# Attention's first rows in another order, with identity products on TensorE ahead of them

### What is the reference?

```python
def sliding_window_attention(x, w_qkv, w_out):           # 16 heads of 32, window 128
    q, k, v = heads(layernorm(x) @ w_qkv.T)
    # rows go in chunks of 128; a chunk sees itself and the chunk before it
    scores = where(band, q @ k2.T / sqrt(32), -inf)
    return (softmax(scores) @ v2) @ w_out.T

x = x + sliding_window_attention(layernorm(x), ...)
x = x + moe(layernorm(x))
x = x + mamba_block(layernorm(x))
x = x + moe(layernorm(x))
```

### What does the change do?

- GpSimd: the masks' and `fold`'s constants go behind the first power, into a function of their own; the memset of `v` goes ahead of that power; `w_v`'s rounding moves here from ScalarE; the split of `w_out` goes behind the first two products of weights.
- ScalarE: the first four exponentials go ahead of the copy of the first values; `w_v`'s rounding is gone.
- VectorE: the memsets of `xo` and `k_keys` go behind the statistics of tile 0; the second tile's normalisation goes ahead of the subtraction for `w_v`; the wait for the spare rows goes behind the first step.
- The DMA queue: `x` of tile 1 waits for `w_q`; the stores of zeros to the spare rows, the second load of `x`, the gate and the second half of the first expert go behind the loads of tiles 2 and 3.
- TensorE: ten products of the identity ahead of the first transposes, two behind them; 8 instead of 18 unused products behind the first values.

```diff
@@ first_constants: ends behind the memset of att_mask; what followed is a function of its own
+def mask_constants(core, g):
+    nc = core.nc
     for which, own, prev in ((0, 0, None), (1, 0, 1), (2, 1, 0)):
...
@@ sync
-            for par in range(2):
-                sp.dma_start(x[:, par], x_in[par]).then_inc(x_loaded[par], 16)
-            sp.wait_ge(base_made, 1)
-            for rows in spare_rows:
-                sp.dma_start(rows[:, 0:D], xo).then_inc(zeroed, 16)
-            sp.dma_start(xn_rows[ROWS:ROWS + SPARE, D:WIDE], core.zero[:]).then_inc(zeroed, 16)
+            sp.dma_start(x[:, 0], x_in[0]).then_inc(x_loaded[0], 16)
+            sp.wait_ge(w_q_in, 16)
+            sp.dma_start(x[:, 1], x_in[1]).then_inc(x_loaded[1], 16)
             sp.wait_ge(w_v_in, 16)
             sp.dma_start(wo, w_out).then_inc(w_out_in, 16)
-            (second load of x; wait for cleared; load of the gate)
...
+            sp.wait_ge(cleared, 3)
             load_half(0, 0)
-            load_half(0, 1)
...
             load(2, 0)
             load(3, 1)
+            load_half(0, 1)
+            (second load of x; load of the gate)
+            sp.wait_ge(base_made, 2)
+            (the four stores to the spare rows)
@@ gpsimd
             first_constants(core, g)
+            nc.gpsimd.memset(v, 0.0).then_inc(cleared, 1)
             pool.wait_ge(base_made, 1)
             norm_power(0)
-            nc.gpsimd.memset(v, 0.0).then_inc(cleared, 1)
+            mask_constants(core, g)
+            split_rows(0)
             norm_power(1)
-            split_rows(0)
+            pool.wait_ge(w_v_in, 16)
+            nc.gpsimd.tensor_copy(wv_parts[0], wqkv[:, :, 2 * D:3 * D]).then_inc(wv_split, 1)
+            weights_out(0, 0)
+            weights_out(0, 1)
             pool.wait_ge(w_out_in, 16)
             split(wo, wo_parts, wo_split, 0)
-            weights_out(0, 0)
-            weights_out(0, 1)
             step(0, False)
@@ vector
-            nc.vector.memset(core.mhalf[:], -0.5)
-            nc.vector.memset(xo, 0.0).then_inc(base_made, 1)
+            nc.vector.memset(core.mhalf[:], -0.5).then_inc(base_made, 1)
+            nc.vector.memset(core.gate[:], 0.0)
             nc.vector.memset(whole[LAST_I:P, 1, HALF - D:HALF], 0.0).then_inc(cleared, 1)
-            nc.vector.memset(core.gate[:], 0.0)
-            nc.vector.memset(k_keys, 0.0).then_inc(cleared, 1)
             link = Chain(dve, chains[0])
             statistics(link, 0, 0, 0)
+            nc.vector.memset(xo, 0.0).then_inc(base_made, 1)
             normalise(0, 0)
+            nc.vector.memset(k_keys, 0.0).then_inc(cleared, 1)
             statistics(link, 1, 1, 0)
             dve.wait_ge(made, FIRST_MADE)
             pick_mask(0)
+            normalise(1, 1)
             dve.wait_ge(wv_split, 1)
             nc.vector.tensor_tensor(wv_parts[1], wqkv[:, :, 2 * D:3 * D], wv_parts[0], ALU.subtract)\
                 .then_inc(wv_split, 1)
-            normalise(1, 1)
-            dve.wait_ge(zeroed, 16 * len(spare_rows) + 16)
             scores_out(0, 0, 0, 0)
             sums_out(0, 0)
             sums_out(0, 1)
             step(link, 0, 0, 0, first=True)
+            dve.wait_ge(zeroed, 16 * len(spare_rows) + 16)
@@ scalar
             keys_out(0, 0)
-            act.wait_ge(w_v_in, 16)
-            nc.scalar.activation(wv_parts[0], wqkv[:, :, 2 * D:3 * D], ACT.Copy).then_inc(wv_split, 1)
+            exponentials(0, 0)
             new_values_out(0, 0)
-            exponentials(0, 0)
             exponentials(0, 1)
@@ tensor
             pe.wait_ge(made, 2)
+            for _ in range(10):
+                nc.tensor.matmul(pv[:, 0:P], core.ident[:], core.ident[:], start=True, stop=True)
             turn_rows(0)
+            for _ in range(2):
+                nc.tensor.matmul(pv[:, 0:P], core.ident[:], core.ident[:], start=True, stop=True)
             pe.wait_ge(w_q_in, 16)
             queries(0)
...
             new_values(0)
-            for _ in range(18):
+            for _ in range(8):
                 nc.tensor.matmul(pv[:], x_parts[0][:, 0], core.halves[:, 0, 0:D], start=True, stop=True)
             step(0, 0, first=True)
```

More of the change, by code:

```diff
@@ L479, in _ @@
             load(3, 1)
+            load_half(0, 1)
+            for par in range(2):
+                sp.dma_start(xres[:, par], x_in[par]).then_inc(again_loaded[par], 16)
+            sp.dma_start(core.gate[:, 0:KD * EXPERTS].rearrange("p (k e) -> p k e", e=EXPERTS), gate).then_inc(gate_in, 16)
+            sp.wait_ge(base_made, 2)
+            for rows in spare_rows:
+                sp.dma_start(rows[:, 0:D], xo).then_inc(zeroed, 16)
+            sp.dma_start(xn_rows[ROWS:ROWS + SPARE, D:WIDE], core.zero[:]).then_inc(zeroed, 16)
             def step(i, par, ahead=True, again=True):
```

### What does the profiler show before the change?

One profiled execution on the slowest core, in us unless ns is written; L12 is line 12 of the kernel. 1 busy time (PEld: TensorE's weight loads), 2 busy tenths in 40 slices (PEclk: granted clock), 3 DMA queues, 4 the chain that ended last, 5 costly groups with the idle time before them and its releaser, 6 DMA issues. The chain is left out here.

```text
span 1575.0 us, 34753 instructions
## 1 busy us (share of the span) xinstructions
PE 1482.7 (94%) x12072; PEld 1245.4 (79%) x12072; DVE 918.0 (58%) x2274; ACT 756.9 (48%) x1898; POOL 603.6 (38%) x477
## 2 busy tenths in 40 slices
PE   5999999999699999978799999999999779999997
PEld 4888888887489999966577787777877548999996
DVE  3676776676623344325697887978878752333332
ACT  2777777777333243224465455654555233323332
POOL 4565565555333344431234222332233212333442
PEclk9999999999799999999899999999999869999999
DMA  6254654654688997442001111001000138888753
GB/s 222 93 169 179 216 178 166 216 185 168 236 271 283 265 255 221 73 69 91 14 22 35 41 35 35 21 35 52 24 22 22 41 138 276 223 244 248 195 88 41
DMA packets 100999, 212.93 MB, mean 135 GB/s; under 512 B 12288, under 2 KB 12288, under 8 KB 99584
## 3 DMA queue, kind: packets, MB, share of 16 engines
q1 hardware_dynamic: 78960, 161.95, 30.1%
q0 software_dynamic: 17472, 41.22, 12.6%
q10 hardware_dynamic: 4432, 7.91, 1.5%
HBM read 137.26 MB, written 73.80 MB: 134 GB/s over the span
## 5 line engine op out<-in xcount | busy, mean ns | idle before, releaser
L1461 PE MATMUL bank<-ring,halves 128*128 x1872 | 331.8, 326 | 3.5 <-ACT halves L1287 3.5
L1461 PEld LDWEIGHTS bank<-ring,halves 128*128 128x128 f32 x1872 | 302.6, 188 | 11.1 <-issue 4.5
L538 POOL TENSOR_TENSOR arena<-arena 128x1024 f32<-128x1024 f32 x64 | 123.3, 1927 | 133.0 <-DVE arena L619 132.7
L1861 DVE SCALAR_TENSOR_TENSOR arena<-arena 128x256 f32<-128x256 f32 x240 | 128.5, 577 | 19.2 <-ACT arena L2084 16.4
L1757 POOL TENSOR_TENSOR arena<-arena 128x1024 f32<-128x1024 f32 x16 | 31.3, 1959 | 278.5 <-ACT arena L2138 239.5
L873 PE MATMUL bank<-arena 128*128 128x128 f32 x1024 | 125.5, 282 | 3.7 <-ACT arena L755 1.8
L873 PEld LDWEIGHTS bank<-arena 128*128 128x128 f32 x1024 | 119.5, 195 | 10.2 <-ACT arena L755 6.1
L774 ACT ACTIVATE arena<-arena 128x256 f32<-128x256 f32 x256 | 126.4, 499 | 1.1 <-DVE arena L611 1.1
L1266 POOL DMA_INDIRECT mid_rows<-arena,slot_rows x39 | 63.1, 1619 | 142.9 <-issue 98.0
L1258 POOL DMA_INDIRECT arena<-normalised_rows,slot_rows x78 | 78.7, 1009 | 100.4 <-DVE arena L1343 52.0
L1287 ACT ACTIVATE halves<-bank 128x512 fp32r<-128x512 f32 x78 | 46.7, 599 | 143.5 <-PE bank L1444 143.5
(11 more groups left out here) (288 smaller groups left out, 3286.2 us busy)
## 6 DMA issues: line engine op xcount, KB each, us to landing
ring<-expert_halves SPq DMA_DIRECT2D x64, 1088.0 KB
expert_halves<-expert_high SPq DMA_DIRECT2D x16, 1088.0 KB, 8.6
expert_halves<-expert_rest SPq DMA_DIRECT2D x16, 1088.0 KB, 10.8
arena<-in_w_dram SPq DMA_DIRECT2D x8, 1088.0 KB, 6.6
normalised_rows<-arena SPq DMA_DIRECT2D x33, 256.0 KB, 2.0
arena<-in_x_dram SPq DMA_DIRECT2D x32, 256.0 KB, 2.7
arena<-mid_rows SPq DMA_DIRECT2D x32, 256.0 KB, 2.8
w_in_raw<-in_in_w_dram ACTq DMA_DIRECT2D x16, 290.0 KB, 5.2
```

Of the source, the lines that this page charges most:

```text
L538: nc.gpsimd.tensor_tensor(held, held, spread(rinv[:, HG * g:HG * g + HG], 2, 2 * P), ALU.mult)\
L1461: last = nc.tensor.matmul(bank[1 + 2 * par + part][:, 0:INTER], rows_parts[a][:, par, k * P:k * P + P], weights(at, b, (2 * k + part) * IN ...
L1861: last = nc.vector.scalar_tensor_tensor(out=slot[:, j], in0=cin[:, c, k:k + PAIR], scalar=taps[:, c, k:k + 1], in1=slot[:, j], op0=ALU.mul ...
```

### How fast was the old version?

| | |
|---|---|
| time, median of 3 runs | 1578.38 us (1574.46 to 1580.59) |
| profiled execution, own time | 1576.73 us |
| span of that execution | 1575.0 us |
| busy, PE / DVE / ACT / POOL | 1482.7 / 918.0 / 756.9 / 603.6 us |
| granted TensorE clock, mean | 0.971 |

### Faster or slower?

Run time went down by 0.9%.

The changed kernel takes 1563.97 us (median of 4 runs, 1563.26 to 1565.05) against 1578.2 us before (1574.46 to 1580.59): 14.2 us less, ratio 0.991 with a 95% interval of 0.9893 to 0.9927. The profiled executions take 1563.7 and 1576.73 us, 13.0 us apart.

A forecast was written before the change was run, and what follows sets the result against it. The prediction took attention as bound by TensorE (19.89 of 20 us busy) behind a serial road to the first turned probabilities. 12 us gained there, less 2 to 4 given back, net about 9.5: 1569 us, between 1564 and 1576.5.

The forecast's parts named there:

- the right road: Serial road to attention's first turned probabilities, at 38.57 us before: expected near 26 us, 12 us gained.
- Earlier power: Start of the kernel: the power stands behind only the statistics instead of all constants, about 1.7 us earlier.
- Identity products: Ahead of the queries: they should make TensorE quick sooner, saving perhaps 1.5 us.
- `w_v`'s subtraction out of the masking's way: Before the masking: subtraction over by about 19 us, masking starting as the scores end, near 20 us instead of 29.
- Exponentials ahead of the values: On ScalarE after the masking: the first exponentials no longer wait for the values, saving some 3 us more.
- Given back by `w_out`'s split: In the first step: the split on GpSimd delays the third weight product, which comes 2 to 4 us late.
- an earlier first step is kept: Attention, bound by TensorE: an earlier first step lasts to the stage's end, and later stages follow; net about 9.5 us.
- The counter-case: Front and first step: queries and keys both run at 6.60 us, the whole 6.4 us split is waited for; 1579 us.

The follow-up runs named there:

- GpSimd's new order alone: The kernel before with only w_v's rounding moved to GpSimd and w_out's split put behind the first two weight products; 1572.2 us, ratio 0.996.

### Why the prediction named the right road and too small a gain

The main cause of the 14.2 us is that the first probabilities of attention are turned (transposed) 14.66 us earlier, at 23.91 instead of 38.57 us. Of that, 12.2 us are still there when the second tile's first probabilities are turned (47.26 instead of 59.47 us; called the second tile's mark below); a repeat of the changed kernel gave 47.39 us. The prediction named this road, with 12 us at the first turn and 9.5 us kept. Its failed step is the size of the first figure, which came out at 14.7 us: the terms of 1.7, 1.5, about 6 and 3 us that it added up measured 2.2, 3.2, 5.5 and 3.7 us.

- **Earlier power, said 1.7 us.** The power begins at 4.84 instead of 6.36 us, the first transposes at 6.05 instead of 8.27: 2.2 us. The normalisation between them took 0.55 us on VectorE, and 1.16 us before, when GpSimd's memset of `v` ran beside it.
- **Identity products, said perhaps 1.5 us.** This is the term that was mis-sized most. The transposes and the queries together became 3.2 us shorter: 0.43 us on the transposes (1.09 to 0.66) and 2.8 us on the 32 query products (6.60 to 3.81). Without the identity products the transposes took 1.09 us and the queries 5.72 us, and the first turn came 2.6 us later, at 26.48 us; so 2.3 of the 3.2 us are shown to be theirs. The other 0.9 us need not come of the change: with GpSimd's new order alone in the kernel before, where nothing that the queries wait for was changed, they took 5.84 us. TensorE's products became quick 4.3 us into the queries there, and 5.9 us into them in the traced execution of before. The prediction reckoned with about half of what lay between the queries' 6.60 and the keys' 3.81 us, where the queries reached the keys' full rate at once.
- **`w_v`'s subtraction out of the masking's way, said 9 us in sum with the two before.** Masking began at 18.08 instead of 29.03 us, 10.95 us in sum; 5.5 of it lie behind the keys, where about 6 had been reckoned. This is the largest part. With the rounding put back on ScalarE the second tile's mark fell back 5.4 us. With GpSimd's new order alone in the kernel before, it came 6.2 us earlier (0.8 of it by the queries' 5.84 us) and the kernel took 1572.2 against 1578.92 us.
- **Exponentials ahead of the values, said some 3 us.** They begin at 19.58 instead of 34.26 us, another 3.7 us. With the copy put back ahead of them they began 2.5 us later and the second tile's mark fell back 2.0 us. Not all of the 3.7 us is the order: from the masking to the exponentials it took 5.2 us before, 1.5 after and 3.7 with the copy put back. The 1.5 us between 5.2 and 3.7 go with the value products ahead of the copy, which ran at a granted clock of 0.50 in the kernel before (3.78 us for the first eight, after 5.38 us of idling) and took 2.14 us in the other two.
- **Given back by `w_out`'s split, said 2 to 4 us.** 14.66 less 12.21 is 2.45 us, as reckoned. What had not been seen is that the old place would be worse: with the split back ahead of the first weights the mark was 1.8 us later. There the weights waited for the split, and TensorE idled 3.36 us and then ran at a granted clock of 0.50.

The four things taken back one at a time cost 2.6, 5.4, 1.8 and 2.0 us at the second tile's mark, 11.8 in sum, near the 12.2 of the whole. They overlap (behind the idle stretches of 2.89 and 3.36 us that two of them opened, TensorE ran at a granted clock of 0.50), so this is a guide to their weight and not an exact split. The earlier power, the cut from 18 to 8 unused products and the new order of the transfers were not put back by themselves. The transfers have a part in it: the load of `w_out`, which waits for `w_v`, was issued at 12.30 us instead of 15.14, so `w_v` lay ready when GpSimd came to round it at 13.64 us; with GpSimd's new order alone it had to wait for `w_v` until 15.33 us.

The prediction's claim that an earlier first step is kept held within a microsecond through attention: the last product with `w_out` came 11.3 us earlier in one trace and 12.2 in the repeat. The counter-case it named, keys and queries both at 6.60 us and a wait for the whole split, did not happen: both took 3.81 us, and the third turn waited 1.34 us. Its sum put 3 us for the two; from the rows it is 4.3 (the 1.5 us reckoned for the queries and 2.8 for the keys).

Between the 12.2 us of the front and the 14.2 us of the medians some 2 us remain, and their cause stays open. With the front's 12.2 us alone the time would have been 1566 us, inside the forecast 1564 to 1576.5; it is these 2 us that took it just below the lower end. The traced executions lie 13.0 us apart, because the traced one of before (1576.73 us) was 1.5 us below its median. In the traces the lead is 11.3 us at the first expert product and 13.6 us at the first channel product of the state-space block: the stretch between took 285.7 us before (285.8 with GpSimd's new order alone), 283.4 us with the change and 283.5 in its repeat. It took 282.5 to 285.0 us in the four kernels with one thing put back, so which part of the change bears on it, if one does, is not shown. Other stretches differ as much between two executions of the same program (30.8 and 32.4 us from the last product with `w_out` to the first expert product). Likewise, the kernel without the identity products lost 2.6 us in front and 6.3 us in all. Whether the start shifts the later stages' clock in a lasting way was not settled.

### What carries over to other kernels?

Follow the beginning of a stage as one chain across engines, mark by mark, and add up what each mark gains. An operation that other engines wait for belongs on the engine that is free when its data lands, and work that is first needed a tile later belongs behind it. An idle stretch ahead of TensorE costs a second time where the products behind it then run at the lower clock (here, after 2.89 us of idling, 3.78 instead of 2.14 us for eight products), so products that fill such a stretch can be worth more than they look. Before a gain is put down to a change, see whether the same stretch, unchanged, differs between two executions: the first queries took 6.60 us in one and 5.84 in another.

### What did the runs show of the hardware?

GpSimd held VectorE up completely. In the kernel before, VectorE's subtraction for `w_v` was started at 23.86 us while GpSimd's for `w_out` ran until 26.50 us (21.99 and 4.51); it ended at 28.65 us, 2.15 us after GpSimd, and took 2.28 us where nothing ran beside it. GpSimd's own time did not change (4.51 us beside it, 4.54 away from it). The Trainium skill, "SBUF — State Buffer", section "Who interferes with whom", says that a VectorE instruction with two SBUF inputs contends with a GpSimd instruction that reads SBUF, and that issue order decides who blocks. The trace agrees: 2.15 us are left for VectorE after GpSimd's end. It agrees the other way round too: with `w_out`'s split put back ahead of the first weights, GpSimd's rounding began at 17.23 us, while VectorE's subtraction for `w_v` ran (15.90 us, 2.28 us long, as alone), and took 2.71 us instead of 1.89.

The column of the granted clock did not show TensorE's slow beginning. Windows of TensorE alone (stretch, length, busy us and products, clock, DMA share, GB/s), without the identity products and then in the changed kernel:

```profile
8.00:10.00 2.00, 1.85 (x9) 1.00 1.05 408
```

```profile
8.00:10.00 2.00, 2.00 (x20) 1.00 1.05 409
```

Both read 1.00, but 9 products fell into one and 20 into the other. In the kernel before, the first 32 products took 206 ns each on the mean (6.60 us) and the next 32 took 119 ns (3.81 us). The trace's list of clock changes explains the column. Its first entry, at the full level, stands at 16.0 us in the kernel before, at 12.2 us without the identity products, at 14.4 us with GpSimd's new order alone and at 5.4 us in the changed kernel; ahead of it nothing is listed, and the column reads 1.00. In the first three of these the entry falls into the queries: from start to start the products follow one another by 213 or 214 ns up to it and by 111 or 112 ns behind it (the first product and the one at the entry aside). In the changed kernel all the query products follow one another at the quick pace; the identity products had run from 1.59 us on. So at the start of these programs the time of one product said more than that column. The Trainium skill, "TensorE: Matmul & The Clock Gate", section "What's actually happening", gives 1.2 GHz as the level of an idle array and 2.4 GHz as that of a busy one. The products' times on the two sides of the entry agree with a step between these levels, by a ratio of 1.9.
